# An attention block on one core: the opening in another order, the centred feed-forward weight from a centred factor, and a shorter last row

**Profiler page.** The page is one execution under the profiler, slowest core; times in us unless marked ns, Lnnn a source line. Parts: engine busy times, 40 slices in busy tenths (PEclk is TensorE's granted clock), DMA queues, the critical chain, the costliest instruction groups (busy, mean ns, idle before and its releaser), DMA issues.

```text
span 59.4 us, 1452 instructions
## 1 busy us (share of the span) xinstructions
PE 53.7 (90%) x534; PEld 37.6 (63%) x534; DVE 39.7 (67%) x95; ACT 35.2 (59%) x80; POOL 24.0 (40%) x37
## 2 busy tenths in 40 slices
PE   0798997999999999999999999999999999999900
PEld 0795984776757756773775675676478364779800
DVE  3204248499795899696998695996848096676360
ACT  5302747289446997489284395296648768628720
POOL 2930058988888999998400000000002104000400
PEclk9999999999999999999999999999999999999999
DMA  0653530001110110100101001000000200200041
GB/s 0 164 147 74 146 92 0 0 0 2 1 12 1 1 1 0 1 1 1 12 1 7 1 1 1 6 12 1 0 1 1 75 14 11 88 0 0 0 132 44
DMA packets 7615, 1.57 MB, mean 26 GB/s; under 512 B 5689, under 2 KB 7609, under 8 KB 7609
## 3 DMA queue, kind: packets, MB, share of 16 engines
q1 hardware_dynamic: 7288, 1.48, 12.7%
q10 hardware_dynamic: 288, 0.00, 0.3%
q0 software_dynamic: 32, 0.00, 0.0%
HBM read 0.92 MB, written 0.52 MB: 24 GB/s over the span
## 4 chain that ended last, share of the span: by engine, by line
PE 87%; DVE 4%; issue 2%; POOL 1%; ACT 1%; POOLq 0%; DVEq 0%; ACTq 0%
PE S L576 22%; PE OB L615 12%; PE E L603 8%; PE S L526 5%; PE MA L558 3%; PE MA L644 3%; PE E L541 3%; PE S L603 3%; PE MB L549 3%; PE MA L639 3%; PE MB L648 3%; PE E L537 2%; DVE kt L400 2%; PE MB L634 1%; PE MA L553 1%
## 5 line engine op out<-in xcount | busy, mean ns | idle before, releaser
L405 DVE TENSOR_REDUCE mx<-S 128x2 f32<-128x512 f32 x30 | 19.2, 683 | 6.2 <-PE S L576 4.7
L284 ACT ACTIVATE ex<-E 128x512 f32<-128x512 f32 x26 | 14.1, 595 | 9.5 <-PE E L603 9.2
L576 PE MATMUL S<-kt,qt 16*128 16x256 f32 (+1 forms) x120 | 17.3, 403 | 0.4 <-DVE kt L400 0.4
L603 PE MATMUL E<-qt,kt 17*128 17x256 f32 (+1 forms) x112 | 17.2, 400 | 0.0
L576 PEld LDWEIGHTS S<-kt,qt 16*128 16x128 f32 (+1 forms) x120 | 10.7, 191 | 5.3 <-DVE mx L405 3.3
L240 POOL TENSOR_TENSOR res<-fr,x1c 128x256 f32<-128x256 f32 x3 | 2.2, 727 | 24.5 <-DVE fr L432 24.5
L603 PEld LDWEIGHTS E<-qt,kt 17*128 17x128 f32 (+1 forms) x112 | 11.1, 184 | 0.2 <-ACT ex L284 0.2
L224 POOL TENSOR_SCALAR pick<-qidx_f 128x128 f32<-128x128 f32 x16 | 10.3, 643 | 1.2
L615 PE MATMUL OB<-ex,vp 128*32 128x256 f32 x112 | 7.5, 385 | 0.2
L615 PEld LDWEIGHTS OB<-ex,vp 128*32 128x32 f32 x112 | 3.1, 109 | 3.7 <-issue 2.6
L526 PE MATMUL S<-ident 128*128 128x128 f32 x17 | 3.4, 353 | 1.9 <-POOL ident L215 1.9
(11 more groups left out here) (144 smaller groups left out, 90.7 us busy)
## 6 DMA issues: line engine op xcount, KB each, us to landing
xs<-in_x_dram SPq DMA_DIRECT2D x4, 128.0 KB, 2.4
qt<-mx SPq DMA_DIRECT2D x32, 1.0 KB, 1.9
out_dram<-res SPq DMA_DIRECT2D x3, 128.0 KB, 1.7
wqkv_n<-in_L_conv_Wqkv_dram SPq DMA_DIRECT2D x1, 192.0 KB, 2.9
out_dram<-res SPq DMA_DIRECT2D x2, 64.0 KB, 1.5
wproj_n<-in_L_conv_Wproj_dram SPq DMA_DIRECT2D x1, 64.0 KB, 2.0
wffn_n<-in_L_ffn_W_dram SPq DMA_DIRECT2D x1, 64.0 KB, 1.9
qidx_i<-in_L_ffn_qidx_dram SPq DMA_DIRECT2D x1, 64.0 KB, 2.0
```

The source lines that it names most:

```text
L284: act.activation(ex[:, v % NE, :, :].rearrange("p t q -> p (t q)"), exp_bank(n)[:, :], ACT.Exp, scale=float(D) ** -0.5).then_inc(ex_ok, 1)
L405: dve.tensor_reduce(mx[:, v, :], max_bank(v)[:, :].rearrange("p (t k) -> p t k", t=NT), AX_X, ALU.max, negate=True).then_inc(max_ok, 1)
L576: last = pe.matmul(max_bank(v)[:, t * T:(t + 1) * T], qt[r:r + n, b, gi, t:T:NT], kt[r:r + n, b, gi, :], start=True, stop=True)
L603: last = pe.matmul(exp_bank(at)[:, t * T:(t + 1) * T], kt[r:r + n, b, gi, t * P:(t + 1) * P], qt[r:r + n, b, gi, :], start=True, stop=True)
```

**Old kernel.**

| what | value |
|---|---|
| median of three runs | 61.79 us (61.54 to 62.31) |
| the profiled execution: its own time | 61.21 us |
| the profiled execution: span from first to last instruction | 59.4 us |
| PE busy | 53.7 us, 90% of the span |
| PEld, DVE, ACT, POOL busy | 37.6, 39.7, 35.2, 24.0 us |

**Reference program.**

```python
t = ln_c(x)                                       # over the 128 channels of a token
t = layernorm(t) * gamma + beta                   # again over channels
q, k, v = split(t @ Wqkv.T + bqkv)                # 8 heads of 16
o = softmax(q @ k.T / sqrt(16)) @ v               # 256 x 256 scores per head and batch
x = x + o @ Wproj.T + bproj
w_lora = NF4_TABLE[qidx] * scales                 # 128 x 128, one scale for 16 values
x = x + ln_t(x) @ w_lora.T @ Wffn.T               # ln_t over channels, the feed-forward part
```

**Modification.** x of batch 0 comes in two transfers of 64 KB, tokens 0 to 127 on SP's queue and 128 to 255 on ACT's, ahead of beta and gamma (which change places); whoever waits for it waits for both. On DVE `avg` is filled first, and `keep_warm` now multiplies `avg` by itself (two passes each) and waits for nothing else: four products before `center1(0)`, one after it and one before `project_k(0)`. The transposes of `wqkv_n` come after `var1(0)`, queries and keys are copied in one instruction, and the biases of queries and keys are computed in another bank ahead of that of the values, which follows later with its own semaphores. `project_k(0)` and `project_q(0)` move ahead of `var1(1)`. `values_of(0)` and the scores of heads 4 and 5 move ahead of the projections of batch 1; ACT writes the first group of batch 1 for queries and keys before the second; on DVE `scale1(1)` comes after two maxima instead of before all; the product with Wproj of the value bias (`bpv`) goes into unit 0.

The product in unit 5 and its copy are gone. In unit 6 DVE takes the mean of each row of `lora_s` off it (three instructions, `lora_c`), and in unit 7 one product gives `w2c_t`. `wl_t` keeps its first half only. In the last row the halves' projections move up, the two products of `xb` with `w2c_t` are gone, and `last_feed` multiplies `x1c`, for which it waits.

```diff
-            sp.dma_start(xs[:, 0, :], x_v[0]).then_inc(x_in[0], 16)
+            sp.dma_start(xs[:, 0, 0:P], x_v[0][:, 0:P]).then_inc(x_in[0], 16)
...
-                pool.wait_ge(x_in[b], 16)
+                pool.wait_ge(x_in[b], 32 if b == 0 else 16)
...
+                act.dma_start(xs[:, 0, P:T], x_v[0][:, P:T]).then_inc(x_in[0], 16)
+                act.dma_start(bcol[:, :], col(beta)).then_inc(affine_in, 16)
                 act.dma_start(gcol[:, :], col(gamma)).then_inc(affine_in, 16)
-                act.dma_start(bcol[:, :], col(beta)).then_inc(affine_in, 16)
...
             square1(1)
-            rstd1(1)
             act.wait_ge(bqk_ok, 2)
             keep_q(0)
+            rstd1(1)
             square1(2)
+            keep_v(0)
             rstd1(2)
-            keep_q(1)
-            keep_k1()
+            keep_q(1, (0,))
+            keep_k1((0,))
             act.wait_ge(pe_wx, 1)
             act.activation(wx_t[:, :, :].rearrange("c a o -> c (a o)"), E1[:, 0:T], ACT.Copy).then_inc(wx_ok, 1)
-            keep_v(0)
-            act.wait_ge(pe_bpv, 1)
-            act.wait_ge(bproj_in, 16)
-            act.activation(bpv[:, :], MA[:, 0:1], ACT.Identity, bias=bpcol[:, 0:1]).then_inc(bpv_ok, 1)
+            keep_q(1, (1,))
+            keep_k1((1,))
...
+            dve.memset(avg[:, :], 1.0 / C).then_inc(avg_ok, 1)
             dve.memset(cmat[:, :], -1.0 / C).then_inc(fill_ok, 1)
             dve.memset(ident[:, :], 0.0).then_inc(fill_ok, 1)
-            dve.memset(avg[:, :], 1.0 / C).then_inc(fill_ok, 1)
...
-            for part in (K, Q):
-                dve.tensor_copy(wqk_t[:, part, :].rearrange("c (h d) -> c h d", d=D), wt[:, part]).then_inc(wqk_ok, 1)
+            dve.tensor_copy(wqk_t[:, :, :].rearrange("c a (h d) -> c a h d", d=D), wt[:, Q:K + 1]).then_inc(wqk_ok, 1)
...
-                if u == W2:
-                    dve.wait_ge(pe_w2, 1)
-                    dve.tensor_copy(w2_t[:, :], OB[:, 0:C]).then_inc(w2_ok, 1)
+                if u == W2C - 1:
+                    dve.wait_ge(lora_ok, 1)
+                    dve.tensor_reduce(lora_m[:, 0:1], lora_s[:, :, :].rearrange("o j k -> o (j k)"), AX_X,
+                                      ALU.add).then_inc(lora_step, 1)
+                    dve.wait_ge(lora_step, 1)
+                    dve.tensor_scalar(lora_m[:, 1:2], lora_m[:, 0:1], 1.0 / C, None, ALU.mult).then_inc(lora_step, 1)
+                    dve.wait_ge(lora_step, 2)
+                    dve.tensor_scalar(lora_c[:, :], lora_s[:, :, :].rearrange("o j k -> o (j k)"), lora_m[:, 1:2], None,
+                                      ALU.subtract).then_inc(lora_step, 1)
...
-            def keep_warm(n, dst):
+            def keep_warm(n):
                 for _ in range(n):
-                    turn(dst, ident[:, :])
+                    pe.matmul(S0[:, 0:P], avg[:, :], avg[:, :], start=True, stop=True)
...
-                if u == W2:
-                    pe.wait_ge(lora_ok, 1)
-                    take(OB, w2_ok, 1)
-                    pe.matmul(OB[:, 0:C], lora_s[:, :, :].rearrange("o j k -> o (j k)"), wffn_t,
-                              start=True, stop=True).then_inc(pe_w2, 1)
                 if u == W2C:
-                    pe.wait_ge(w2_ok, 1)
+                    pe.wait_ge(lora_step, 3)
                     take(OB, w2c_ok, 1)
-                    pe.matmul(OB[:, 0:C], cmat[:, :], w2_t[:, :], start=True, stop=True).then_inc(pe_w2c, 1)
+                    pe.matmul(OB[:, 0:C], lora_c[:, :], wffn_t, start=True, stop=True).then_inc(pe_w2c, 1)
...
-                    pe.matmul(OB[:, 0:C], wproj_n[:, :], cmat[:, :], start=True, stop=True)
-                    pe.matmul(OB[:, C:2 * C], wproj_n[:, :], w2c_t[:, :], start=True, stop=True).then_inc(pe_wl, 1)
+                    pe.matmul(OB[:, 0:C], wproj_n[:, :], cmat[:, :], start=True, stop=True).then_inc(pe_wl, 1)
...
             def last_feed(t):
-                pe.matmul(LG[t][:, T:T + P], wl_t[:, 1, :], ot[:, L, t * P:(t + 1) * P], start=False, stop=True).then_inc(last_f, 1)
+                pe.wait_ge(last_x1c, t + 1)
+                pe.matmul(LG[t][:, T:T + P], w2c_t[:, :], x1c[:, L, t * P:(t + 1) * P], start=True, stop=True).then_inc(last_f, 1)
```

More of the change, by code:

```diff
@@ L330, in _ @@
                     keep_v(b)
+                if u == 0:
+                    act.wait_ge(pe_bpv, 1)
+                    act.wait_ge(bproj_in, 16)
+                    act.activation(bpv[:, :], MA[:, 0:1], ACT.Identity, bias=bpcol[:, 0:1]).then_inc(bpv_ok, 1)
                 b = due(CENTER1, u)
@@ L443, in _ @@
             keep_k(0)
+            for v in (0, 1):
+                maximum(v)
+            dve.wait_ge(pe_bv, 1)
+            dve.tensor_tensor(bsum[:, V:V + 1], MB[:, T:T + 1], braw[:, V:V + 1], ALU.add).then_inc(bv_ok, 1)
             scale1(1)
-            for v in range(GH):
+            for v in (2, 3):
                 maximum(v)
@@ L479, in _ @@
             dve.wait_ge(pe_wl, 1)
-            dve.tensor_copy(wl_t[:, :, :].rearrange("c a o -> c (a o)"), OB[:, 0:T]).then_inc(wl_ok, 1)
+            dve.tensor_copy(wl_t[:, :], OB[:, 0:C]).then_inc(wl_ok, 1)
             turn_o(LATE_G)
@@ L505, in _ @@
                                   ALU.add).then_inc(last_x1c, 1)
+                if t == 0:
+                    scale2(2)
+            for t in range(NT):
                 dve.wait_ge(last_f, t + 1)
@@ L659, in _ @@
             last.then_inc(pe_w, 1)
-            var1(0)
             center1(1)
-            keep_warm(4, S0[:, 0:P])
             pe.wait_ge(affine_in, 32)
-            pe.wait_ge(wqk_ok, 2)
-            pe.wait_ge(wv_ok, 1)
-            take(MB, bsum_ok, 1)
-            pe.matmul(MB[:, 0:1], wqk_t[:, Q, :], bcol[:, :], start=True, stop=True)
-            pe.matmul(MB[:, 1:2], wqk_t[:, K, :], bcol[:, :], start=True, stop=True)
-            pe.matmul(MB[:, 2:3], wv_t[:, :], bcol[:, :],
-                      start=True, stop=True).then_inc(pe_bb, 1)
-            var1(1)
-            keep_warm(4, S0[:, 0:P])
+            pe.wait_ge(wqk_ok, 1)
+            for part in (Q, K):
+                last = pe.matmul(S1[:, part:part + 1], wqk_t[:, part, :], bcol[:, :], start=True, stop=True)
+            last.then_inc(pe_bb, 1)
+            keep_warm(1)
             project_k(0)
             project_q(0)
+            var1(1)
             center1(2)
@@ L678, in _ @@
                     score_max(v, t)
+            pe.wait_ge(wv_ok, 1)
+            values_of(0)
+            pe.wait_ge(k_ok, NG)
+            take(MB, bv_ok, 1)
+            pe.matmul(MB[:, T:T + 1], wv_t[:, :], bcol[:, :], start=True, stop=True).then_inc(pe_bv, 1)
             var1(2)
+            for t in range(NT):
+                for v in (4, 5):
+                    score_max(v, t)
             project_k(1)
@@ L687, in _ @@
             for t in range(NT):
-                for v in (4, 5):
-                    score_max(v, t)
-            values_of(0)
-            for t in range(NT):
                 for v in (6, 7):
                     score_max(v, t)
-            pe.wait_ge(wx_ok, 1)
-            take(MA, bpv_ok, 1)
-            pe.matmul(MA[:, 0:1], wproj_t, bsum[:, V:V + 1], start=True, stop=True).then_inc(pe_bpv, 1)
             for u in range(UNITS):
@@ L712, in _ @@
                     values_of(b)
+                if u == 0:
+                    pe.wait_ge(wx_ok, 1)
+                    pe.wait_ge(bv_ok, 1)
+                    take(MA, bpv_ok, 1)
+                    pe.matmul(MA[:, 0:1], wproj_t, bsum[:, V:V + 1], start=True, stop=True).then_inc(pe_bpv, 1)
                 b = due(CENTER1, u)
```

57 lines of the change are left out of this document (28 added, 29 removed).

**After the run.** The edit saved 3.4% of the run time.

The changed kernel took **59.97 us** (median of 4 runs, 59.65 to 60.81) beside 62.02 for the kernel before on the same chip: ratio 0.966 [0.955, 0.976]. Two further measurements gave 0.977 [0.972, 0.981] and 0.986 [0.981, 0.992]: faster in all three, by more than 2% beyond doubt in the first alone. The forecast was 60.2, or 0.974 of the median before.

The account below looks back on a forecast made before the run. PE bounds the kernel (87% of the chain); opening 1.15, unit 5 0.1, unit 7 -0.1, `wl_t` 0.2 and last row 0.2 sum to 1.55, from the median 61.79 to 60.2 us; range 59.6 to 60.7, eight in ten 59.2 to 61.4.

Parts of the forecast that it names:

- the opening: Everything up to the loop of units: an earlier start and new order bring 0.9 to 1.25, taken as 1.15.
- Start: PE's `center1(0)` starts at 3.2 instead of 3.85, set by x's landing; gain 0.65, between 0.35 and 1.0.
- Tokens and keys: Opening: batch 0's tokens run from 6.48 to 6.96; key projection starts at 7.05 instead of 8.39, a gain of 1.3.
- First scores: Opening on PE: scores start 1.84 after the key projection, at 8.9; the moved pairs fit into the wait for queries.
- From the scores to the loop: DVE's row of eight maxima takes 5.9 instead of 5.82, so the eighth ends near 15.95, 1.25 earlier.
- my two gates: Into the loop: the eighth maximum, 1.25 earlier, and the fourth maximum's transfer for unit 0's exponentials, 0.9 earlier.
- rival 1: Unit 0 waits for ACT's queries or the fourth maximum lands after 2.6: 0.6 of the gain goes, 60.8; 20%.
- Unit 5: Taking out the product, 0.22 of the chain, gains 0.1 because the next unit waits for a maximum.
- Unit 7: PE's product waits 0.2 for DVE's three new instructions of unit 6, taken as 0.9 long; counted as 0.1 lost.
- `wl_t` and the last row: Dropping the second half of `wl_t` gains 0.2 (0 to 0.22); the shorter last row gains 0.2 (0 to 0.3).
- The clock: PE's clock in the opening: a rise near 4.7 as before; passes 0.216 apart after 5.5 would show the forecast wrong.
- rival 2: PE's gaps in the opening keep the clock at 1.2 GHz until the first scores: 2.9 lost, 63.1; 6%.

Follow-up runs that it names:

- e2: Changed kernel with x of batch 0 back in one transfer on SP's queue; 60.57 us, 0.977 of the kernel before.
- e6: Changed kernel with the second variance and two filler products back ahead of the first key and query projections; 60.59 us, 0.985 of the kernel before.
- e4: Opening of the kernel before with the changed weights and last row; 61.38 us, 0.989 of the kernel before.
- e7: Changed kernel, but POOL finishes the decode before the biases of batches 1 to 3; 60.09 us, 0.982 of the kernel before.
- e8: e7 plus `scale1(1)` before the first maximum, `project_k(1)` before heads 4 and 5, decode's sum and scaling ending unit 5; 60.39 us, 0.981 of before.
- e12: The changed kernel measured once more, nothing altered; 60.64 us, 0.986 of the kernel before.
- e13: Changed kernel with the identity made first and fillers multiplying it, three ahead of `center1(0)` instead of four; 60.14 us, 0.979 of the kernel before.
- e3: Changed opening with the weights and last row of the kernel before; 60.95 us, 0.981 of the kernel before.
- e5: Changed kernel without any filler product; 62.33 us, 1.015 of the kernel before.

**Why the prediction was right, and where its sum was not.**

The time (59.97, then 60.53 and 60.64) lies within 0.5 of the forecast of 60.2, and the direction and the main cause (the opening) are as forecast. The sum of 1.55 is not: with the clock rising alike it is 1.07. So it is in part luck that the first measurement came out below the forecast and not above it. Of the 0.48 between the two sums 0.17 is the opening, 0.21 a collision in unit 5 that I had at nothing, and 0.08 unit 7. By its own steps:

- **Start.** Forecast 3.2, between 2.85 and 3.5; measured 3.19 with one transfer and 2.91 to 3.06 with two. The second half landed after 2.0 to 2.2, near the row of 64 KB and not after the 2.4 that I took. "DMA: Bandwidth & Descriptors" of the Trainium skill, "Issuing engines are not separate DMA queues", would have the split save issue time alone; the landing was earlier than that. The time did not move (0.977 with and without the split).
- **Tokens and keys.** Forecast 6.48 and 7.05; in e2 6.62 and 7.31. Here 0.26 went: the variance came 4.92 - 3.19 = 1.73 after `center1(0)`, not 1.58, and the filler that I had given no cost stood between the tokens (ready at 7.10) and the keys.
- **First scores.** 1.83 after the keys, forecast 1.84. The moved pairs do fit into the wait for the queries. e6 shows the same from the other side: 0.5 for the order.
- **From the scores to the loop: the mis-sized step.** I had the eighth maximum 5.9 after the first, because DVE's idle 0.42 would go and pay for `scale1(1)` and the value bias. It did not go: it is 0.33 (15.16 in e2), behind PE's projections by the order of PE's rows, though no run took it away. The row took 16.45 - 10.30 = 6.15, so the eighth maximum ends 17.19 - 16.45 = 0.74 earlier, and `center1(3)` with it, where I had 1.25: 0.26 was lost by the keys and 0.25 here. But the loop follows the first exponential, not `center1(3)` (lines behind this list). From there to `project_o(0)` it is 12.87 before and 12.77 or 12.78 in e4, e6, e7, e8, e12 and e13, whichever opening they have; from `center1(3)` it is 12.81 behind the old opening (e4) and 12.57 behind the new (e7). By the exponentials the opening brought 17.37 - 16.39 = 0.98. Between my two gates, 1.25 and 0.9, I took 1.15, near the upper one, and the lower was nearer: `score_exp` of unit 0 starts at 15.23 in e2 and at 16.13 before, 0.90 earlier. Whether the fourth maximum or PE's own list sets it is not shown: in e2 it comes right behind PE's scores, and 1.99 after the end of the fourth maximum, whose transfer takes about 2.0. Of rival 1 neither condition came true: ACT was idle for 1.32 ahead of the queries of batch 1 in e2, and the landing did not take 2.6.
- **Unit 5.** Forecast 0.1, measured 0.12, by luck. 0.24 of it belongs to the opening (0.98 - 0.74), 0.09 is the product (e4), and 0.21 is lost again where `on` meets POOL (12.99 in e2 against 12.78), which I had not seen. Nor had I seen that behind the new opening the product would cost 0.44 (e3).
- **Unit 7.** The chain on DVE took 0.24 + 0.15 + 0.29 and two gaps, 34.09 - 33.33 = 0.76; forecast 0.9. The loss is 0.18, forecast 0.1: nothing of it was hidden by unit 8's waits.
- **`wl_t` and the last row.** 0.20 and 0.21, forecast 0.2 and 0.2; e3, without them, has 8.73 and 3.97.
- **The clock.** I expected passes 0.108 apart after 5.5, and had named the slower pace as a sign of being wrong. In the change's first profile and in e12 they were at the lower pace until about 7, where rival 2 has the gain gone; but both spans, 58.93 and 58.81, stay under the 59.42 of before. It cost 9.71 - 9.14 = 0.57 at the first scores, and 0.67 in e12; behind the old opening a rise at 7.8 costs 11.38 - 10.23 = 1.15 (e4 against before). Rival 2's price of 2.9 belongs to a rise near 11, as in e5: 2.24. The late rise may also be why the ratio moved between 0.966 and 0.986. The mean granted clock of every run is on record: of the changed kernel's 18 runs the eight at 1.000 took 59.65 to 60.37, and seven at 0.989 to 0.997 took 60.64 to 60.81 (three more, at 0.970 to 0.989, took 61.52 to 63.08). Its two profiles with a late rise have 0.996 and 0.994. Of the runs behind the three ratios none of three, three of six and three of five belong to the group below 1.000. This is read from the lists and not tried, and the runs at 1.000 still differ between the measurements (means 59.86, 60.29 and 60.23).

The first exponential and `project_o(0)` in the kernel before, in e2 and in e7, timelines of ACT and PE:

```profile
17.37 1.08 ACT L284 ACTIVATE ex<-E 128x512 f32<-128x512 f32 x2 [0.89 <-PE E L603]
...
30.24 0.61 PE L634 MATMUL MB<-ot,wx_t 128*128 128x256 f32 x2
```

```profile
16.39 1.08 ACT L285 ACTIVATE ex<-E 128x512 f32<-128x512 f32 x2 [0.31 <-PE E L619]
...
29.38 0.70 PE L650 MATMUL MB<-ot,wx_t 128*128 128x256 f32 x2 [0.18 <-DVE ot L425]
```

```profile
16.21 1.09 ACT L291 ACTIVATE ex<-E 128x512 f32<-128x512 f32 x2 [0.31 <-PE E L625]
...
28.98 0.70 PE L656 MATMUL MB<-ot,wx_t 128*128 128x256 f32 x2
```

No version is shown to be faster than the change: e7 has the shortest span, 57.94, which is 1.48 under the kernel before and near the forecast's 1.55 (its `on` meets nothing, and it has x in two transfers), but its interval overlaps.

**What to carry to other kernels.**

When a stage starts earlier, ask of each later wait whether it moves along: POOL's decode did not, and so a product that had cost 0.09 came to cost 0.44, and `on` met POOL. An idle gap in the row of the next engine pays for moved work only if what released it moves too (0.42 here, of which 0.33 stayed). Measure what an opening brings at the step that the loop follows: the wrong mark, `center1(3)`, showed 0.74 of 0.98. And hold two profiles against each other only where the clock rose at the same time, since spans of 58.93 and 58.35 here differ by little else.
